# Scatter stage of a graph kernel: one read-back transfer for three pairs, later sums, earlier loads

**Profiler page.** One profiled execution on the slowest core, in us unless ns is written; L12 is line 12 of the kernel. 1 busy time (PEld: TensorE's weight loads), 2 busy tenths in 40 slices (PEclk: granted clock), 3 DMA queues, 4 the chain that ended last, 5 costly groups with the idle time before them and its releaser, 6 DMA issues. The chain is left out here.

```text
span 5428.5 us, 118933 instructions
## 1 busy us (share of the span) xinstructions
PE 3745.2 (69%) x23756; PEld 2779.1 (51%) x23757; DVE 3453.1 (64%) x10166; ACT 2635.8 (49%) x6674; POOL 3379.9 (62%) x3384
## 2 busy tenths in 40 slices
PE   1366676777777777777665457777777777777774
PEld 1254454666665666666555434444444444444442
DVE  3665556778777777777655665555555555555555
ACT  0111111334333333443564257677777777777774
POOL 2037777677777777777300077777777777777771
PEclk8587878999999999999998755555555555555555
DMA  3565534786687767776555533333333333333334
GB/s 108 124 144 131 116 89 124 182 190 163 161 191 186 170 160 159 160 159 157 148 155 137 128 82 76 76 80 74 74 79 74 74 78 74 77 74 74 79 73 108
DMA packets 585091, 646.65 MB, mean 119 GB/s; under 512 B 109233, under 2 KB 518642, under 8 KB 584632
## 3 DMA queue, kind: packets, MB, share of 16 engines
q1 hardware_dynamic: 413279, 396.10, 31.3%
q0 software_dynamic: 107328, 215.37, 15.5%
q10 hardware_dynamic: 64153, 32.28, 2.4%
HBM read 459.60 MB, written 196.53 MB: 121 GB/s over the span
## 5 line engine op out<-in xcount | busy, mean ns | idle before, releaser
L1154 POOL DMA_INDIRECT message_rows<-m_rows,m_place x1664 | 1727.3, 1038 | 597.9 <-issue 509.7
L1561 POOL DMA_INDIRECT g_rows<-h_rows,g_place x1664 | 1610.8, 968 | 586.6 <-issue 424.1
L1730 PE MATMUL g_ps<-g_rows,g_member 128*128 128x129 f32 x3328 | 1204.8, 494 | 446.4 <-DVE acc L1662 240.9
L1730 PEld LDWEIGHTS g_ps<-g_rows,g_member 128*128 128x128 f32 x3328 | 830.8, 311 | 744.5 <-issue 360.1
L1085 PE MATMUL m_ps_sum<-m_back,m_match 128*128 128x128 f32 x4992 | 685.8, 288 | 463.9 <-ACT m_match L1126 458.4
L1115 ACT COPY m_rows<-m_ps_rows 128x512 f32<-128x512 f32 x416 | 243.6, 585 | 1539.4 <-PE m_ps_rows L1068 956.9
L1085 PEld LDWEIGHTS m_ps_sum<-m_back,m_match 128*128 128x128 f32 x4992 | 607.8, 196 | 528.4 <-issue 377.6
L1800 ACT ACTIVATE g_member<-g_away,g_weight,g_minus 128x128 f32<-128x128 f32 x1664 | 820.1, 493 | 61.0 <-PE g_ps L1730 0.4
L1662 DVE SCALAR_TENSOR_TENSOR acc<-acc,g_shrink,g_ps 128x129 f32 x1664 | 577.6, 347 | 395.9 <-DVE acc L1662 208.8
L1795 ACT ACTIVATE g_away<-iota,dst_cols 128x128 f32<-128x128 f32 x1664 | 644.9, 388 | 0.0
L1010 DVE TENSOR_TENSOR sum_rows<-sum_rows,m_ps_sum 128x128 f32 x1248 | 358.7, 287 | 352.8 <-PE m_ps_sum L1085 206.0
(11 more groups left out here) (275 smaller groups left out, 4796.7 us busy)
## 6 DMA issues: line engine op xcount, KB each, us to landing
m_back<-message_rows SPq DMA_DIRECT2D x1248, 129.0 KB
m_wide<-item_dst SPq DMA_DIRECT2D x416, 128.0 KB
g_wide<-item_dst SPq DMA_DIRECT2D x104, 512.0 KB
message_rows<-zero SPq DMA_DIRECT2D x392, 129.0 KB, 4.8
m_high<-item_high SPq DMA_DIRECT2D x416, 87.0 KB
message_rows<-m_rows,m_place POOLq DMA_INDIRECT x1664
g_rows<-h_rows,g_place POOLq DMA_INDIRECT x1664
pre_rows<-sum_rows ACTq DMA_DIRECT2D x14, 448.0 KB, 6.5
```

The costliest lines, as they stand in the source:

```text
L1154: pool.indirect_dma_start(k.table_d[:], bass.IndirectOffsetOnAxis(place[:, r, t:t + 1], 0), rows[:, r, t, :], None, bounds_check=SPOTS - 1 ...
L1561: pool.indirect_dma_start(rows[:, r, j, 1:D + 2], None, k.h1_d[:], bass.IndirectOffsetOnAxis(place[:, r, j:j + 1], 0)).then_inc(row_in[r], 16)
L1730: pe.matmul(ps[:, j % BANKS, 0:D + 1], member[:, j % SLOTS], rows[:, r, j, 0:D + 1], start=True, stop=True).then_inc(summed, 1)
```

**Starting point.**

- time, median of 3: 5391.46 us (5389.07 to 5396.03)
- profiled execution: 5430.26 us, span 5428.5 us
- PE / DVE / ACT / POOL busy, share of the span: 69% / 64% / 49% / 62%
- DMA, mean over the span: 119 GB/s
- `message_rows<-m_rows` indirect scatters (POOL, 1,664): 1727.3 us busy, 1038 ns each
- `m_back<-message_rows` read-back (sync queue): 1,248 transfers of 129 KB

**Task.**

```python
x_col = x[col]
alpha = sigmoid(x_col @ Wa_w + Wa_b)
neigh = x_col * alpha
aggr = segment_sum(neigh, row, num_segments=x.shape[0])
out = tanh(x @ Wn_w + Wn_b + (aggr @ Wg_w + Wg_b))
```

**Change tried.** Four things change. The three pairs of a group come in one transfer from the address of the first; the table is longer by two pairs, and two pairs behind each part's end are zeroed (`end_at`). The sync queue loads the addresses of four groups at once, and VectorE the tile numbers of four groups. TensorE sums a group behind the group whose rows are picked, and VectorE adds two groups behind the matrix it makes, where it was one. The broadcast rows (`wide`, `high`) have four buffers where they had two, and are brought up to four groups ahead. Beside these, `src_tiles` is kept in BF16.

```diff
-    act.dma_start(k.table_d[SPOTS:SPOTS + ALIGN, :].rearrange("(p j) d -> p (j d)", j=2), k.zero[:])
+    act.dma_start(k.table_d[SPOTS:SPOTS + PG * ALIGN, :].rearrange("(q p j) d -> p q (j d)", p=P, j=2),
+                  bc(k.zero[:].unsqueeze(1), [P, PG, 2 * WIDE]))
...
+    for n in range(PARTS):
+        link_up(dve.tensor_scalar(k.end_at[:, n:n + 1], upto[0:1, n, TILES - 1:TILES], float(n * PAIRS), float(ALIGN), ALU.add, ALU.mult))
...
+    for end in load_numbers(nc, mybir.EngineType.SP, k.end_at[:], SPOTS - 2 * ALIGN):
+        sp.dma_start(k.table_d[bass.ds(end, 2 * ALIGN), :].rearrange("(q p j) d -> p q (j d)", p=P, j=2),
+                     bc(k.zero[:].unsqueeze(1), [P, 2, 2 * WIDE])).then_inc(ended, 16)
+    sp.wait_ge(ended, 16 * PARTS)
...
-    wide = c.sb("m_wide", [P, 2, W * P], BF16)
+    wide = c.sb("m_wide", [P, RING, W * P], BF16)
...
-    high = c.sb("m_high", [STACK, 2, W * P], BF16)
+    high = c.sb("m_high", [STACK, RING, W * P], BF16)
...
     def bring(i, r):
-        g, s = RING * i + r, r % 2
-        wait(sp, members, g - 1)
-        wait(sp, picks, g - 1)
+        g = RING * i + r
+        wait(sp, members, g - RING + 1)
+        wait(sp, picks, g - RING + 1)
...
-    def fetch(i, r):
-        h = RING * i + r
-        at = load_numbers(nc, mybir.EngineType.SP, row_of[:, pairs(h)], SPOTS)
-        wait(sp, totals, PG * (h - RING + 1))
-        for q in range(PG):
-            sp.dma_start(back[:, r, q], k.table_d[bass.ds(at[q], ALIGN), :].rearrange("(p j) d -> p (j d)", j=2)
-                         ).then_inc(back_in[r], 16)
+    def places_of(i):
+        return load_numbers(nc, mybir.EngineType.SP, row_of[:, bass.ds(i * RING, RING), 0], SPOTS)
+    def fetch(i, r, at):
+        wait(sp, totals, PG * (RING * (i - 1) + r + 1))
+        sp.dma_start(back[:, r], k.table_d[bass.ds(at[r], PG * ALIGN), :].rearrange("(q p j) d -> p q (j d)", p=P, j=2)
+                     ).then_inc(back_in[r], 16)
...
-    def add(h, s):
-        tiles = load_numbers(nc, mybir.EngineType.DVE, tile_of[:, pairs(h)], TILES - 1)
+    def homes(h, n):
+        return load_numbers(nc, mybir.EngineType.DVE, tile_of[:, bass.ds(h * PG, n * PG)], TILES - 1)
+    def add(h, s, tiles):
         dve.wait_ge(totals, PG * (h + 1))
...
     def step(i, n, sums):                      # VectorE
+        top = RING * (i - LAG)
+        if sums:
+            skip = 2 if isinstance(top, int) and top == 0 else 0
+            tiles = homes(top - 2 + skip, RING - skip)
         for r in range(RING):
...
-            if sums and not (isinstance(h, int) and h == 0):
-                add(h - 1, (r - 1) % 2)
+                if r >= skip:
+                    add(top + r - 2, r % 2, tiles[PG * (r - skip):])
...
     with dve.Fori(LATE, SUMS) as i:
+        tiles = homes(RING * i - 2, RING)
         for r in range(RING):
             choose(i, r)
-            add(RING * i + r - 1, (r - 1) % 2)
+            add(RING * i + r - 2, r % 2, tiles[PG * r:])
...
     def step(i, n, sums):                      # TensorE
...
-            if sums:
-                sum_up(i - LAG, r)
+            h = RING * (i - LAG) + r
+            if sums and not (isinstance(h, int) and h == 0):
+                sum_up(h - 1, (r - 1) % RING)
...
     with pe.Fori(LATE, SUMS) as i:
         for r in range(RING):
-            sum_up(i, r)
+            sum_up(RING * i + r - 1, (r - 1) % RING)
+    sum_up(RING * SUMS - 1, RING - 1)
...
-    k.src_tile = q.sb("src_tiles", [P, ITEMS])
+    k.src_tile = q.sb("src_tiles", [P, ITEMS], BF16)
```

More of the change, by code:

```diff
@@ L476, in _ @@
             act.wait_ge(k.zeroed, 1)
-            act.dma_start(k.table_d[SPOTS:SPOTS + ALIGN, :].rearrange("(p j) d -> p (j d)", j=2),
-                          k.zero[:]).then_inc(k.emptied, 16)
+            act.dma_start(k.table_d[SPOTS:SPOTS + PG * ALIGN, :].rearrange("(q p j) d -> p q (j d)", p=P, j=2),
+                          bc(k.zero[:].unsqueeze(1), [P, PG, 2 * WIDE])).then_inc(k.emptied, 16)
             act.dma_start(k.x_d[NODES:NODES_P, :], k.zero[0:NODES_P - NODES, 0:D]).then_inc(k.x_copied, 16)
@@ L647, in stage_nodes0 @@
         psM = c.ps("n_psM", [P, 8, 2, D])
-        filled = c.sem("n_filled")
+        filled, ended = c.sem("n_filled"), c.sem("n_ended")
         held, noted, wts, zeroed, tail_in, bias_in, biased = (
@@ L868, in stage_messages0 @@
         chunks = back[:].rearrange("p r q (j d) -> p r (q j) d", j=2)
-        wide_in = [c.sem("m_wide_in0"), c.sem("m_wide_in1")]
+        wide_in = [c.sem(f"m_wide_in{r}") for r in range(RING)]
         members, hots, picks, ranked, read, spots, places, types, masked, summed, rowed, counted = (
@@ L897, in stage_messages0 @@
         tile_of = k.pair_row[0:1, 0].rearrange("a r p -> a (r p)")
-        row_of = k.pair_row[0:1, 1].rearrange("a r p -> a (r p)")
+        row_of = k.pair_row[0:1, 1].rearrange("a r (g q) -> a (r g) q", q=PG)
         @block.sync
@@ L902, in bring @@
             def bring(i, r):
-                g, s = RING * i + r, r % 2
-                wait(sp, members, g - 1)
-                wait(sp, picks, g - 1)
-                sp.dma_start(wide[:, s], group(dsts, g).partition_broadcast(P)).then_inc(wide_in[s], 16)
-                sp.dma_start(high[:, s], group(highs, g).partition_broadcast(STACK)).then_inc(wide_in[s], 16)
-            def fetch(i, r):
-                h = RING * i + r
-                at = load_numbers(nc, mybir.EngineType.SP, row_of[:, pairs(h)], SPOTS)
-                wait(sp, totals, PG * (h - RING + 1))
-                for q in range(PG):
-                    sp.dma_start(back[:, r, q], k.table_d[bass.ds(at[q], ALIGN), :].rearrange("(p j) d -> p (j d)", j=2)
-                                 ).then_inc(back_in[r], 16)
+                g = RING * i + r
+                wait(sp, members, g - RING + 1)
+                wait(sp, picks, g - RING + 1)
+                sp.dma_start(wide[:, r], group(dsts, g).partition_broadcast(P)).then_inc(wide_in[r], 16)
+                sp.dma_start(high[:, r], group(highs, g).partition_broadcast(STACK)).then_inc(wide_in[r], 16)
+            def places_of(i):
[4 more added lines that the diff above has]
+                             ).then_inc(back_in[r], 16)
             def clear(i, n):
@@ L924, in step @@
             def step(i, n, clears, sums):
+                if sums:
+                    at = places_of(i - LAG)
                 for r in range(RING):
@@ L927, in step @@
                     if sums:
-                        fetch(i - LAG, r)
+                        fetch(i - LAG, r, at)
                 if clears:
@@ L953, in late @@
             def late(i):
+                at = places_of(i)
                 for r in range(RING):
-                    fetch(i, r)
+                    fetch(i, r, at)
             late(LATE)
@@ L962, in _, with matrices @@
         def _(dve):
-            def matrices(g, s, i):
+            def matrices(g, r, i):
+                s = r % 2
                 wait(dve, summed, g - 1)
-                dve.wait_ge(wide_in[s], 32 * (i + 1))
-                dve.tensor_scalar(member[:, s].rearrange("p w e -> p (w e)"), wide[:, s], k.iota_p[:, 0:1], None,
+                dve.wait_ge(wide_in[r], 32 * (i + 1))
+                dve.tensor_scalar(member[:, s].rearrange("p w e -> p (w e)"), wide[:, r], k.iota_p[:, 0:1], None,
                                   ALU.is_equal).then_inc(members, 1)
@@ L972, in matrices @@
                 wait(dve, ranked, g - 1)
-                dve.tensor_scalar(pick[:, s], high[:, s], k.type_row[:, 0:1], None, ALU.is_equal).then_inc(picks, 1)
+                dve.tensor_scalar(pick[:, s], high[:, r], k.type_row[:, 0:1], None, ALU.is_equal).then_inc(picks, 1)
             def results(g, r, i):
@@ L998, in choose @@
                 h = RING * i + r
-                dve.wait_ge(back_in[r], 16 * PG * (i + 1))
+                dve.wait_ge(back_in[r], 16 * (i + 1))
                 wait(dve, totals, PG * (h - 1))
@@ L1012, in step @@
             def step(i, n, sums):
+                top = RING * (i - LAG)
+                if sums:
+                    skip = 2 if isinstance(top, int) and top == 0 else 0
+                    tiles = homes(top - 2 + skip, RING - skip)
                 for r in range(RING):
                     g = RING * i + r
-                    matrices(g, r % 2, RING // 2 * i + r // 2)
-                    h = RING * (i - LAG) + r
+                    matrices(g, r, i)
                     if sums:
                         choose(i - LAG, r)
-                    if sums and not (isinstance(h, int) and h == 0):
-                        add(h - 1, (r - 1) % 2)
+                        if r >= skip:
+                            add(top + r - 2, r % 2, tiles[PG * (r - skip):])
                     if not (isinstance(g, int) and g == 0):
@@ L1038, in _ @@
             with dve.Fori(LATE, SUMS) as i:
+                tiles = homes(RING * i - 2, RING)
                 for r in range(RING):
```

(14 more changed lines are left out.)

**Predicted.** Bounds: GpSimd's scatter issue, 5.1 us a group, while sums run beside it; then ScalarE at 1.8 us, about 2.1 us a group with TensorE in the loop. 5,391 - 85 gave about 5,306 us, range 5,250 to 5,370.

**Outcome.** Slower: a run takes 2.4% more time than it did.

| | before | changed | ratio (95% interval) |
|---|---|---|---|
| time, median | 5392.98 us | 5523.84 us | 1.0243 (1.0225 to 1.0261) |
| profiled execution | 5430.26 us | 5526.49 us | |
| first to last scatter | 348.0 to 2641.2 us | 343.3 to 2744.5 us | |
| last scatter to last sum | 273 us | 304 us | |

The kernel became slower by 131 us. Its scatters end 103 us later and the sums that run alone after them take 31 us more. (The profiled execution of the kernel before is 37 us above its median; the excess lies after the last sum, where the change does nothing: 2,514 us there against 2,476 us in the profiled execution of the changed kernel.)

The account below looks back on a forecast made before the run.

Parts of the forecast that it names:

- 45 us in the scatter that has sums beside it: Scatter with sums beside it: later sums and rows four groups ahead recover about 45 of GpSimd's 75.8 us wait for places.
- 40 us in the sums that run alone after it: Sums alone after the scatters: fewer sync queue issues bring a group from 2.5 to about 2.1 us, 40 us over 104.
- The step that failed: Sums alone: VectorE needs 1.4 us a group plus its number loads, which got no figure; about 2.1 us a group claimed.
- the two terms of the sum: About 45 us saved in the scatter with sums beside it, and 40 us in the sums alone after it.
- The rival that was named: Scatter: one 387 KB transfer holds the queues, stretching 1,247 scatters by 0.08 us each, to 5,405 us; chance of slower 0.07.

**Why the prediction was wrong.**

The forecast was 5,306 us, 85 us below the kernel before: 45 us in the scatter that has sums beside it and 40 us in the sums that run alone after it. Measured were 5,524 us, 131 us above it.

- **The step that failed** is the price of VectorE's number loads, which was left at nothing. For the sums that run alone, one sentence charged VectorE "1.4 us plus its number loads" a group and went on to 2.1 us without a figure for the loads. In the scatter, where 103 of the 131 us were lost, the loads have no term at all, and neither has a fall of TensorE's clock. The change had been counted as a saving on the sync queue, where numbers went from twelve to four per four groups. On VectorE the count stays at twelve; they only move, from three behind each match matrix to twelve at the head of the loop. There they are 3.4 us of idle VectorE in each of 76 loops (261 us from 890 us to the last scatter), and 3.2 us per loop in the sums that run alone.

- **The main cause of the slower time is that batch of twelve loads.** With the loads put back to three per group, and all else of the change kept, the kernel took 5,302 us; the batch costs 222 us. Added alone to the kernel before, it made it 3.7% slower (5,589 us).

- **It costs twice.** While VectorE loads, TensorE gets no matrices, stands still for 3.7 us, and its granted clock falls from 1.00 to 0.50 for the next group. With unread matmuls that keep TensorE busy through the same idle time the kernel took 5,386 us: 138 of the 222 us came back, with the scatter's clock at 1.00 and VectorE's idle time unchanged. In the traces the scatters end 178 us later with the batch than without it (2,744 against 2,567 us); 142 us of that vanish when TensorE is fed, 35 us remain. This split is approximate, since the fed kernel's clock of 1.00 is above the 0.98 without the batch, and it holds for the changed kernel only: the batch added alone to the kernel before put off the last scatter by 146 us with the clock at 0.93 over that stretch, and there the clock's share was not measured. The sums that run alone take 304 us with the batch and 239 us without. There TensorE was not fed, so how those 65 us divide is not shown; their clock was 0.80 against 0.97. (178 and 65 are more than 222 because in these two traces the part behind the last sum, which the change does not touch, took 2,476 us with the batch and 2,493 us without.)

- **Why three loads at a time are cheap.** Twelve loads in 3.4 us are 0.28 us each, an estimate from the idle time of the loop's head, where only a 0.26 us operation stands in front of them. Behind the match matrix (0.55 us) three of them left 88 us of idle time in 310 groups, on average 0.28 us a group or 1.1 us in four groups, where the batch left 3.4. The Trainium skill, "Perfetto Trace Analysis", section "Per-engine timelines", says that a VectorE instruction is handed to a queue and the sequencer goes on to the next. By that, loads that the sequencer does while queued work still runs would be hidden. The two idle times fit that; no run measured one load by itself. Two thirds of a batch remained even behind five queued operations: moved there, it still left 2.2 us in one loop of its trace, and a ratio of 1.0147 to the kernel before.

- **What the two terms of the sum were to bring did come once the loads were put back,** though the total agrees in part by luck. GpSimd's wait for the places fell from 75.8 to 29.3 us, by 46 us where 45 were forecast. But the last 1,247 scatters (1,249 with the loads put back) took 1,677 us where they had taken 1,742, 65 us less: plain gaps between scatters shrank by 11 us and the scatters became a little shorter, which the prediction had held fixed. VectorE's additions hardly wait for the sums any more (142.3 us before, 1.5 us then), but 59.3 us of waiting for them came back ahead of the match matrix. The sums that run alone went from 273 to 239 us, 34 us where 40 were forecast, at 2.1 us a group (23 transfers in 48.27 us), the figure that the prediction had stated without working it out. The total, 89 us below the kernel before, is the forecast 85 within 5%; the two stretches gave 99 us in the traces, 14 more than forecast, so that closeness is partly chance. (The prediction had the sums alone from 2,645 to 2,922 us; in the trace the last scatter starts at 2,641 and the last sum at 2,914.)

- **The rival that was named did not happen.** One transfer of 387 KB was to stretch each scatter by 0.08 us, a price taken from no row. The scatters took 1,035 ns on average from 1,600 to 2,400 us with it (loads put back), 1,046 before. ScalarE did wait more for scatters to land (377.1 against 87.2 us in those 800), but GpSimd waited for ScalarE's rows only 2.4 us from 890 us on, so it cost next to nothing.

- **The later sums were a suspect in the trace** (VectorE's match matrix waits 2 us for them once per loop). Putting them back with the batch kept gave 5,584 us, so they help by 60 us there. How the 89 us divide among the one transfer, the later sums and the four buffers was not tried.

**What to carry to other kernels.**

Loads of numbers into registers are work of the engine's instruction stream: when they are gathered into a batch, ask what is queued on that engine in front of them and who waits for what stands behind them. Here three at a time behind an operation that runs anyway left 0.28 us of idle time a group; twelve at the head of a loop left 3.4 us on VectorE and 3.7 us on TensorE, which waits for VectorE's matrices. And where an idle time ends in matmuls, price it with the clock: read the granted clock and the duration of the same matmuls just after the gap and a group later (2.07 and 1.12 us here).

**What the runs showed of the hardware.**

In the scatter of the changed kernel the fall of the clock cost more than the idle time that brought it about: about 142 us against 35 us. Work that nobody reads, 14 matmuls in each four groups, made the kernel 2.5% faster (5,524 to 5,386 us), with the clock held at 1.00 and VectorE idle as long as without it; it still loses 84 us to the kernel without the batch. The clock also fell where the gap was shorter: with the batch moved behind the first group's matrices TensorE stood still for 2.27 us in one loop, the clock went from 1.00 to 0.50 behind it, the eight matmuls again took 2.07 us, and the clock of the scatter was 0.87.
